# A four-layer graph network on one chip: block loads, first norms and row-sum inverses moved between GpSimd and VectorE

**Trace summary.** The page is one execution under the profiler, slowest core; times in us unless marked ns, Lnnn a source line. Parts: engine busy times, 40 slices in busy tenths (PEclk is TensorE's granted clock), DMA queues, the critical chain, the costliest instruction groups (busy, mean ns, idle before and its releaser), DMA issues.

```text
span 331.6 us, 6059 instructions; the slowest of 8 cores (327.9 to 331.6 us)
## 1 busy us (share of the span) xinstructions
PE 300.8 (91%) x2244; PEld 284.9 (86%) x2244; DVE 220.9 (67%) x469; ACT 153.0 (46%) x335; POOL 157.4 (47%) x252
## 2 busy tenths in 40 slices
PE   2788997979968899999999999999999998899992
PEld 1666896768968899999999999989988998899991
DVE  0677379765999757448764537693699559967452
ACT  2686468494554343213443212474367526443522
POOL 0343299964968610004960001343674365974732
PEclk9999999799998999999999999999999999999997
DMA  7999999932000000000000000000000000000131
GB/s 199 284 341 333 254 328 320 339 87 104 3 0 0 3 0 2 2 0 2 1 3 0 2 0 2 0 2 1 2 0 3 0 2 0 1 2 1 54 139 68
DMA packets 6944, 23.89 MB, mean 72 GB/s; under 512 B 768, under 2 KB 1152, under 8 KB 6656
## 3 DMA queue, kind: packets, MB, share of 16 engines
q1 hardware_dynamic: 4608, 15.08, 14.5%
q0 software_dynamic: 2304, 8.39, 8.2%
HBM read 21.37 MB, written 2.10 MB: 71 GB/s over the span
## 4 chain that ended last, share of the span: by engine, by line
PE 53%; DVE 16%; POOL 11%; DMA 7%; ACT 6%; issue 5%; SPq 1%; POOLq 0%; DVEq 0%; ACTq 0%
PE product_ps L522 39%; DMA stage_adj<-in_adj_rows 7%; PE x_ps L455 5%; DVE y L895 4%; POOL mixed L1026 3%; PE product_ps L455 3%; DVE y L891 2%; POOL mixed L1023 2%; PE turn_ps L412 2%; PE product_ps L469 2%; POOL rstd L1037 2%; DVE f_lo L825 2%; PE logit_ps L469 2%; ACT f_hi L679 1%; DVE mixed L866 1%
## 5 line engine op out<-in xcount | busy, mean ns | idle before, releaser
L522 PE MATMUL product_ps<-f_hi,adj 128*128 128x256 f32 x768 | 189.6, 288 | 3.4 <-DVE f_lo L825 1.7
L522 PE MATMUL product_ps<-f_lo,adj 128*128 128x256 f32 x768 | 186.1, 283 | 0.0
L522 PEld LDWEIGHTS product_ps<-f_hi,adj 128*128 128x128 f32 x768 | 146.9, 191 | 5.4 <-DVE f_lo L825 2.3
L522 PEld LDWEIGHTS product_ps<-f_lo,adj 128*128 128x128 f32 x768 | 147.2, 192 | 0.0
L1033 POOL TENSOR_SCALAR rstd<-mean_var 128x2 f32<-128x2 f32 x32 | 8.2, 255 | 112.3 <-DVE mean_var L914 111.7
L654 ACT ACTIVATE x<-y,shift,rstd 128x256 f32<-128x256 f32 x63 | 34.2, 595 | 30.5 <-POOL shift L1039 30.5
L582 ACT ACTIVATE xt_hi<-turn_ps 128x512 fp32r<-128x512 f32 x32 | 18.9, 596 | 61.6 <-PE turn_ps L412 61.6
L825 DVE SCALAR_TENSOR_TENSOR f_lo<-product_ps,norms,f_hi 128x256 fp32r<-128x256 f32 x40 | 19.2, 479 | 27.1 <-ACT f_hi L738 25.1
L455 PE MATMUL x_ps<-w_hi,xt_hi 128*128 128x512 f32 (+1 forms) x80 | 29.2, 365 | 4.5 <-DVE w_lo L920 3.4
L738 ACT ACTIVATE f_hi<-product_ps,norms 128x256 fp32r<-128x256 f32 x32 | 14.5, 472 | 36.2 <-PE product_ps L522 36.2
L810 DVE TENSOR_TENSOR xt_lo<-turn_ps,xt_hi 128x512 fp32r<-128x512 f32 x32 | 21.8, 685 | 12.2 <-ACT xt_hi L582 11.9
(11 more groups left out here) (92 smaller groups left out, 522.6 us busy)
## 6 DMA issues: line engine op xcount, KB each, us to landing
stage_adj<-in_adj_rows SPq DMA_DIRECT2D x16, 512.0 KB, 9.2
adj<-in_adj_t POOLq DMA_DIRECT2D x16, 512.0 KB, 11.3
x<-in_x SPq DMA_DIRECT2D x4, 512.0 KB, 5.5
stage_adj<-in_weights SPq DMA_DIRECT2D x1, 1024.0 KB, 5.3
out<-x SPq DMA_DIRECT2D x1, 1024.0 KB, 4.1
out<-x SPq DMA_DIRECT2D x3, 256.0 KB, 2.2
gate<-in_weights SPq DMA_DIRECT2D x1, 512.0 KB, 7.2
constants<-in_small SPq DMA_DIRECT2D x1, 258.5 KB, 10.3
```

Of the source, the lines that this page charges most:

```text
L522: last = nc.tensor.matmul(product_bank(step, stage, t), block, f, start=(m == 0 and part is f_hi), stop=(m == T - 1 and part is f_lo))
```

**Starting point.**

| | us |
|---|---|
| median of 3 runs | 334.6 |
| lowest, highest | 332.57, 336.25 |
| the profiled execution's own time | 333.35 |
| its span, slowest core | 331.6 |
| spans of all cores | 327.9 to 331.6 |
| PE busy | 300.8 (91%) |
| DVE busy | 220.9 (67%) |
| POOL busy | 157.4 (47%) |
| ACT busy | 153.0 (46%) |

**Reference program.**

```python
def _L0_gnn_ref(x, adj, theta, W_h, W_t, b_t):          # layer 2 is of the same form
    in_degrees = jnp.sum(jnp.abs(adj), axis=-1)
    norm = ((in_degrees + 1e-06) ** (-0.5))[..., None]
    f_hom = jnp.einsum('bnd,de->bne', x, theta) * norm
    f_hom = jnp.einsum('bnm,bmd->bnd', adj, f_hom) * norm
    f_het = jnp.einsum('bnd,de->bne', x, W_h)
    gate = jax.nn.sigmoid(jnp.einsum('bnd,de->bne', x, W_t) + b_t)
    return jax.nn.elu(gate * f_hom + (1.0 - gate) * f_het)

def _L1_gnn_ref(h, adj, W, conv_w, conv_b):
    h_trans = jnp.einsum('bni,oi->bno', h, W)
    adj_norm = adj / (adj.sum(axis=2, keepdims=True) + 1e-9)
    curr = h_trans
    out = conv_w[0] * curr
    for k in range(1, 4):
        curr = jnp.einsum('bnm,bmo->bno', adj_norm, curr)
        out = out + conv_w[k] * curr
    out = out + conv_b[0]
    return jnp.where(out >= 0, out, 0.2 * out)

def _L3_gnn_ref(x, adj, weight, bias):
    return jnp.einsum('bnm,bmo->bno', adj, jnp.einsum('bni,io->bno', x, weight)) + bias

x = _layernorm(x + _L0_gnn_ref(x, adj, ...), axis=-1)   # and so for layers 1, 2 and 3
```

**Patch.** Only block 0 of the first graph is issued behind the first norms; blocks 1 to 7 follow the second ones. The second graph's eight blocks become two DMAs of four blocks (2 MB), at the places of the two groups of four before, and the product waits for four blocks at once. The first norms of the second graph are made before the second of these DMAs instead of at the start of its own step. The low part of the chain layer's weights is made two rounds later. take_sums does its work in three VectorE operations instead of five (the two that took a scalar operand alone become one with two tensors and one with broadcast operands), and for the first graph it stands behind the second graph's flag in place 1 instead of behind tile 1 of place 2.

```diff
-FIRST_LOADS = ([0, 1, 2], [3, 4, 5, 6, 7])
-SECOND_LOADS = ([], [0, 1, 2, 3], [4, 5, 6, 7])
+FIRST_LOADS = ([0], [1, 2, 3, 4, 5, 6, 7])
+SECOND_LOADS = ((0, 0), (0, 4), (4, 8))
...
+        def adj_there(s, m):
+            return adj_loaded[s][m if s == 0 else next(end - 1 for first, end in SECOND_LOADS if first <= m < end)], 16
...
-                            pe.wait_ge(adj_loaded[step.slot][m], 16)
+                            pe.wait_ge(*adj_there(step.slot, m))
...
-                nc.vector.tensor_scalar(norms[:, s, INV_SUM, :], sums[:, s, 1, :], ROW_SUM_EPS, None,
-                                        ALU.add).then_inc(dve_shifted.sem, 1)
+                nc.vector.scalar_tensor_tensor(norms[:, s, INV_SUM, :], sums[:, s, 1, :], ROW_SUM_EPS, sums[:, s, 1, :],
+                                               ALU.add, ALU.max).then_inc(dve_shifted.sem, 1)
                 dve.wait_ge(dve_shifted.sem, dve_shifted.at(step, 1))
                 nc.vector.reciprocal(norms[:, s, INV_SUM, :], norms[:, s, INV_SUM, :]).then_inc(dve_inv.sem, 1)
                 dve.wait_ge(dve_inv.sem, dve_inv.at(step, 1))
-                for k in range(1, TAPS):
-                    nc.vector.tensor_scalar(norms[:, s, CONV + k, :], norms[:, s, INV_SUM, :],
-                                            taps[:, k:k + 1], None, ALU.mult)
+                nc.vector.tensor_tensor(norms[:, s, CONV + 1:CONV + TAPS, :],
+                                        norms[:, s, INV_SUM:INV_SUM + 1, :].to_broadcast([P, TAPS - 1, T]),
+                                        taps[:, 1:TAPS].unsqueeze(2).to_broadcast([P, TAPS - 1, T]), ALU.mult)
...
-                    if step.layer == CHAIN and t == SUMS_AFTER:
+                    if step.place == 3 and t == SUMS_AFTER:
                         take_sums(step)
...
                 if step.layer == 0:
                     find_flag(step)
+                if step.place == 1:
+                    take_sums(STEPS[2])
...
             def load_second(n):
-                if not SECOND_LOADS[n]:
+                first, end = SECOND_LOADS[n]
+                if first == end:
                     return
                 pool.wait_ge(load_x[1][1], 16)
                 pool.sem_inc(waits_apart, 1)
-                for m in SECOND_LOADS[n]:
-                    load_adj(1, m)
+                pool.dma_start(adj[1][:, first:end, :],
+                               adj_t[1, first:end].rearrange("m p n -> p m n")).then_inc(adj_loaded[1][end - 1], 16)
...
-                if step.layer == 0:
+                if step.place == 0:
                     find_norms(step, 0)
...
-                    if step.place == 1 and u == 0:
+                    if step.place == 1 and u == 2:
 
                         pool.wait_ge(w_hi_made, EARLY)
                         nc.gpsimd.tensor_tensor(w_lo[:, :, PLACE[FIRST], :], weight_f32(FIRST),
...
                 if step.place == 0:
+                    find_norms(STEPS[1], 0)
                     load_second(2)
```

More of the change, by code:

```diff
@@ L351, in stage_free, with first_there @@
                 sp.sem_inc(waits_apart, 1)
-            def adj_there(m):
-                sp.wait_ge(adj_loaded[0][m], 16)
+            def first_there(m):
+                sp.wait_ge(*adj_there(0, m))
                 sp.sem_inc(waits_apart, 1)
@@ L363, in _ @@
                 if n == T - 1:
-                    adj_there(X_BEHIND)
+                    first_there(X_BEHIND)
                     load_half_x(1, 0)
@@ L367, in _ @@
                     sp.dma_start(second_weight, weights[:, FIRST]).then_inc(load_second, 16)
-                    adj_there(ROWS_BEHIND)
+                    first_there(ROWS_BEHIND)
             sp.dma_start(constants[:, D:], small[:, D:]).then_inc(load_small, 16)
@@ L615, in end_sums @@
                     for m in range(T):
-                        act.wait_ge(adj_loaded[s][m], 16)
+                        act.wait_ge(*adj_there(s, m))
                         act.sem_inc(waits_apart, 1)
```

**Predicted.** Up to about 75 us loads and small engines following one another were taken to bound the kernel, later TensorE. Gains of 1.0 + 2.2 + 2.3 = 5.5 us, less about 1 us, took 334.6 to 330.1 us, range 326.5 to 333.8 us.

**Effect.** Change in run time: -1.1%.

The changed kernel took 329.67 us (median of 4 runs) beside 333.62 us before, a ratio of 0.9887 with a 95% interval of 0.9859 to 0.9915: 1.1% faster. The profiled execution took 329.78 us, its span on the slowest core is 328.0 us, and the cores lie between 325.1 and 328.0 us.

The account below looks back on a forecast made before the run.

Parts of the forecast that it names:

- Opening: Kernel start: with two block loads issued later, the last row tiles land sooner and the work behind them gains 1.0 us.
- Issue time of the second graph's loads: GpSimd's busy run, 41 to 67 us: each merged DMA takes half of 2.25 us, 1.1 us each, 2.2 us gained.
- Earlier norms: Second graph's f_hi on ScalarE: the 3.63 us wait goes, but ScalarE then waits for GpSimd's mixed; counted as nothing.
- Row sums: VectorE at 99.83 us: first graph's tiny operations leave the path, ScalarE's f_hi bounding part; 2.3 us gained, second graph's nothing.
- About 1 us lost to collisions: Taken off the summed gains: about 1 us lost to collisions, among them the last rows not landing sooner.
- The slower ending: Blocks 4 and 6 land about 3 us later, SyncE holds the second graph's x and rows, everything loaded shifts: 337.6 us.

**Why the prediction came out right, and which of its terms were not.**

The forecast was 330.1 us, a fall of 4.5 us; measured were 329.67 us against 333.62 us, a fall of 3.95 us (ratio 0.9887). The main cause is that the first graph's row sums left VectorE's path in the chain layer: with this part alone, three operations in place of five and moved ahead to where GpSimd is mostly idle, the kernel took 331.17 us, about 2.4 us less than before. The rest comes from GpSimd's run of work in the first layer, 1.5 us shorter, by the merged loads and the moved norms together. The total was near partly by luck: the 1.0 us counted for the opening did not come at all and about equals the 1 us taken off for collisions, the loads were counted too high, the earlier norms too low, and the forecast started from 334.6 us, where 333.62 us were measured beside the change.

1. *Opening, 1.0 us forecast: failed.* The step was that fewer loads ahead of the last row tiles let product and mix start earlier. With only the first graph's blocks 1 and 2 moved back, VectorE's first mix of gate and product came at 38.66 us on the median core (38.06 us before) and the time was 333.34 us, ratio 0.9984 with an interval across 1; the mean span of the eight cores, as a median over the runs, was 329.99 us with and without it. The wait for rows went, but seven loads issued together occupy GpSimd for 3.78 us, where five took 2.72 us, ahead of norms that ScalarE needs, and on the slowest core ScalarE waited 1.07 and 0.70 us for those. The forecast had looked at what the DMA queue carries and not at who issues it. That the slowest core's first mix was 0.66 us earlier in the changed kernel shows nothing: cores differ by up to 4 us there.

2. *Issue time of the second graph's loads, 2.2 us forecast: mechanism right, size off both ways.* The step was that one DMA of four blocks takes GpSimd half the time of four DMAs, and that all of it comes back. Each merged load took 0.86 us of GpSimd instead of 2.25 us, 1.39 us less and not the 1.1 us assumed. But the stretch they lie in, from that first mix to ScalarE's last exponential of the first step, shrank only by 1.51 us in the changed kernel, since GpSimd soon runs ahead of VectorE: behind the first load it idles 1.13 us for statistics. With the merged loads alone it idled behind the second too, 1.15 us, and the stretch fell by 0.83 us only; the kernel took 332.62 us, ratio 0.9977.

3. *Earlier norms, nothing forecast: right for the move alone, missed beside the merged loads.* ScalarE's 3.63 us wait for norms was not counted, because behind it ScalarE waits for GpSimd anyway. With the norms moved alone the wait reappeared, 4.65 us long, ahead of that exponential, the same stretch stayed at 24.69 us (24.75 before), and the kernel took 333.88 us, ratio 1.0022. Beside the merged loads the move is worth about 0.7 us, the difference of the 1.51 and 0.83 us above. The rows show why: the norms, made ahead of the second load, take the time that GpSimd would else idle behind it, and there is no wait there in the changed kernel. The two parts were not run as a pair without the others; but the row sums and the first graph's loads, each run alone, left this stretch at 24.75 and 24.76 us, and the ratios of the four parts alone multiply to 0.991, against 0.9887 for all together, which points the same way but lies within their uncertainty.

4. *Row sums, 2.3 us forecast: right.* The step was that the tiny operations leave VectorE's path, and that ScalarE bounds what this gives. Alone they gave about 2.4 us for 3.74 us of operations; in the changed kernel on the slowest core VectorE then waits 0.58 us for ScalarE's f_hi at the old place. The stretch from the last mix of the first layer to the chain layer's second product fell from 12.7 to 10.1 us, of which 0.4 us came back later. With the place moved and the five old operations kept, they took 0.92 us instead of 3.74 us and the kernel 331.14 us, a fall of about 2 us (ratio 0.9939); with the three new operations at the old place they still took 2.41 us and the kernel 332.19 us, a fall of 1.5 us (ratio 0.9954). So either edit gives most of the gain, and together they add little. The reading of the long tiny operations as waiting was right, and the runs show for what: at the old place an addition or multiplication of 8 or 24 elements a partition lasts until the GpSimd operation running beside it ends (VectorE 101.18 us, GpSimd 101.16 us; 102.55 and 102.52 us). The Trainium skill, SBUF — State Buffer, section "SBUF: two separate sides", says of the ports that VectorE and GpSimd share that they are "an exclusive lock, not a bandwidth split", also for a VectorE operation with two SBUF inputs; these ends agree. The inversion, one input to one output, took 0.20 us even wholly beside a GpSimd operation of 0.62 us.

5. *About 1 us lost to collisions: not borne out as such.* It held that the last rows might not land sooner; the waits for them went, and the opening gained nothing for the reason above. What was lost is of another kind. On the slowest core 0.69 us went between the last exponential of the first step and the second graph's flag (VectorE's finding from the bits of its rows), where TensorE was granted a lower clock (0.50 between 58 and 62 us, 0.69 between 62 and 66 us); on the median core this stretch took 12.44 us, 12.39 before. From the chain layer's second product to the end the slowest core took 0.19 us longer than before and the median core 0.50 us. No run shows what causes the latter. The slower ending, in which late blocks of the first graph shift all that is loaded behind them (337.6 us), did not come: SyncE issued the second graph's rows from 37.40 us on, 37.24 before.

**What to carry to other kernels.**

A tiny operation with a time far above its size is a question of what runs beside it: look at the other engine's timeline at its end, and first try moving it to where that engine is idle; here that gave about 2 of 2.4 us with the operations unchanged. Time taken off one engine of a ping-pong pair is worth only as much as the other engine is ahead; what stands next in the queue decides whether the rest becomes idle time, so two edits that give little or nothing alone can be worth more together. Putting loads behind each other on an engine that also computes delays what it computes next, even where the DMA queue gains.

**What the hardware showed beside that.**

GpSimd's issue costs were far from proportional to bytes: 0.86 us for 2 MB in one DMA, 2.25 us for the same in four, 3.79 us for 3.5 MB in seven. Nor do packets explain it: GpSimd's queue carried 2304 packets before and 2208 after, which is 576 for four blocks apart and 528 for four together. And a short idle time of TensorE was followed by a lower granted clock. Stretches of the changed kernel, slowest core (the stretch and its length, then busy time of TensorE, its weight loads, VectorE, ScalarE and GpSimd, then granted clock, DMA share and GB/s):

```profile
50.00:54.00 4.00, 4.00 (x28) 3.70 (x27) 3.93 (x5) 3.80 (x9) 3.75 (x4) 1.00 1.03 309
54.00:58.00 4.00, 1.13 (x5) 0.57 (x4) 3.85 (x8) 4.00 (x10) 3.60 (x6) 0.96 1.05 341
58.00:62.00 4.00, 3.70 (x12) 3.22 (x13) 4.00 (x7) 0.51 (x2) 3.60 (x2) 0.50 1.07 298
62.00:66.00 4.00, 4.00 (x20) 3.54 (x19) 2.47 (x4) 3.20 (x8) 2.53 (x3) 0.69 1.05 328
66.00:70.00 4.00, 4.00 (x25) 3.49 (x24) 2.99 (x5) 4.00 (x11) 2.56 (x3) 1.00 0.67 242
```

The kernel before, on its slowest core:

```profile
54.00:58.00 4.00, 1.81 (x10) 1.20 (x8) 3.85 (x8) 3.09 (x6) 3.93 (x6) 1.00 1.04 308
58.00:62.00 4.00, 3.63 (x12) 3.19 (x13) 1.83 (x4) 0.56 (x2) 3.61 (x7) 0.57 1.06 301
62.00:66.00 4.00, 4.00 (x24) 3.32 (x23) 4.00 (x6) 2.92 (x7) 3.84 (x3) 1.00 1.08 369
```

In the changed kernel TensorE was busy 1.13 of 4 us between 54 and 58 us, was granted half its clock (1.2 of 2.4 GHz) between 58 and 62 us, and was back at full clock behind 66 us. Its last exponential of the first step stands at 62.77 us, within the stretch at the lower clock. The kernel before had such a drop too, but was back at full clock from 62 us on, ahead of that exponential at 64.95 us, and lost nothing by it (12.39 us to the flag). On the slowest core of the changed kernel the second graph's flag came 13.08 us behind it, and VectorE waited 0.46, 0.57 and 0.32 us for TensorE on the way; on four cores that stretch was 12.39 to 12.41 us. Of two further cores, one lost 0.56 us and shows 0.50 and then 0.88; the other lost 0.35 us, but its 0.61 and 0.97 are as good as those of a core that lost nothing (0.60 and 0.97), and its ScalarE waited 0.24 us for a row tile. That the lower clock is what took this part of the gain back on the slowest core is read from these rows and was not tried by itself.
